# A router's small VectorE pieces moved behind a PSUM copy, a layer norm moved from ScalarE to VectorE, and a router's steps spaced apart

**Trace summary.** One profiled execution on the slowest core, in us unless ns is written; L12 is line 12 of the kernel. 1 busy time (PEld: TensorE's weight loads), 2 busy tenths in 40 slices (PEclk: granted clock), 3 DMA queues, 4 the chain that ended last, 5 costly groups with the idle time before them and its releaser, 6 DMA issues. The chain is left out here.

```text
span 1380.4 us, 30747 instructions
## 1 busy us (share of the span) xinstructions
PE 1164.6 (84%) x9252; PEld 971.9 (70%) x9252; DVE 988.0 (72%) x3637; ACT 859.1 (62%) x2301; POOL 719.0 (52%) x739
## 2 busy tenths in 40 slices
PE   2899999999999999999928999179878887379992
PEld 2677777777777777777727999147665666269992
DVE  6677787877778787777655676638886787646674
ACT  3588878787778878778724555167544555145551
POOL 2676668686776868677433666200120312536562
PEclk9999999999999999999958999679989898689996
DMA  7999995000000000000032222300000000122225
GB/s 236 216 215 217 211 210 99 2 17 2 13 6 5 13 1 17 1 12 8 10 141 68 75 69 63 128 0 1 7 21 7 24 11 17 37 67 73 73 67 187
DMA packets 116462, 91.33 MB, mean 66 GB/s; under 512 B 8859, under 2 KB 105134, under 8 KB 116064
## 3 DMA queue, kind: packets, MB, share of 16 engines
q1 hardware_dynamic: 103360, 67.38, 21.8%
q0 software_dynamic: 9120, 16.94, 3.7%
q10 hardware_dynamic: 3840, 5.27, 1.1%
HBM read 30.08 MB, written 61.37 MB: 66 GB/s over the span
## 5 line engine op out<-in xcount | busy, mean ns | idle before, releaser
L935 ACT ACTIVATE sc<-sc,mx 128x256 f32<-128x256 f32 x512 | 253.8, 500 | 0.4 <-DVE mx L1016 0.4
L1322 POOL DMA_INDIRECT yt<-yo,xt x156 | 163.3, 1047 | 131.8 <-DVE yo L1428 102.3
L1016 DVE CUSTOM_DVE_ANT_0 sc<-ps,masks 128x256 f32<-128x256 f32 x512 | 186.4, 421 | 50.7 <-PE ps L801 50.4
L1143 POOL TENSOR_TENSOR rot<-rot,sin 128x512 f32<-128x512 f32 x128 | 163.4, 1277 | 108.9 <-DVE rot L1024 108.0
L606 POOL DMA_INDIRECT xg<-r_xw,r_slot x128 | 128.2, 1002 | 165.4 <-DVE r_slot L583 133.0
L944 ACT COPY pT<-pt 128x512 f32<-128x512 f32 x256 | 139.5, 589 | 113.3 <-PE pt L810 113.3
L1382 ACT ACTIVATE hT<-ph,b 128x256 f32<-128x256 f32 x312 | 122.5, 476 | 93.9 <-PE ph L1345 93.8
L810 PE MATMUL pt<-ident,sc 128*128 128x128 f32 x1024 | 144.1, 281 | 14.4 <-DVE V L1036 13.0
L810 PEld LDWEIGHTS pt<-ident,sc 128*128 128x128 f32 x1024 | 109.8, 141 | 60.7 <-issue 43.0
L1363 PE MATMUL py<-w2s,hT 128*128 128x128 f32 x1248 | 152.3, 275 | 0.2
L1363 PEld LDWEIGHTS py<-w2s,hT 128*128 128x128 f32 x1248 | 146.2, 192 | 0.8 <-ACT hT L1382 0.8
(11 more groups left out here) (246 smaller groups left out, 2526.6 us busy)
## 6 DMA issues: line engine op xcount, KB each, us to landing
xg<-zeros SPq DMA_DIRECT2D x76, 520.0 KB, 9.7
xt<-xg SPq DMA_DIRECT2D x78, 130.0 KB, 2.1
got<-yt SPq DMA_DIRECT2D x8, 512.0 KB, 9.1
got<-yt ACTq DMA_DIRECT2D x6, 512.0 KB, 8.8
yt<-yo,xt POOLq DMA_INDIRECT x156, 2.3
xg<-r_xw,r_slot POOLq DMA_INDIRECT x128, 2.3
w<-in_w SPq DMA_DIRECT2D x1, 2048.0 KB, 8.5
out_x<-x SPq DMA_DIRECT2D x8, 256.0 KB, 4.8
```

What stands on the lines that cost most here:

```text
L935: nc.scalar.activation(sc[:, b, h, :], sc[:, b, h, :], ACT.Exp, scale=-1.0, bias=mx[:, b, h:h + 1], accum_out=ls[:, c % 2, b, h:h + 1]).th ...
L1016: nc.vector.tensor_tensor_reduce(sc[:, b, h, :], ps[:, h, (b % 2) * 2 * P:(b % 2 + 1) * 2 * P], masks[:, 0 if first else 1, :], -float(HD) ...
L1143: ch.mark(nc.gpsimd.tensor_tensor(rot[:, which, :], rot[:, which, :], s.sin[:, pos(v // CHUNKS)], ALU.mult))
L1322: nc.gpsimd.indirect_dma_start(out=s.yt, out_offset=bass.IndirectOffsetOnAxis(ap=xt[:, k, r, HID:HID + 1].bitcast(U32), axis=0), in_=yo[:, ...
```

**Old kernel.**

- median of 3 runs: 1380.97 us (1380.95 to 1381.19)
- profiled execution: 1382.15 us, span 1380.4 us
- TensorE matmul busy: 1164.6 us (84%)
- VectorE busy: 988.0 us (72%)
- ScalarE busy: 859.1 us (62%)
- TensorE busy in 240 to 300 us (window attention): 59.09 of 60 us
- TensorE busy in 300 to 360 us (window attention): 58.16 of 60 us
- TensorE busy in 1000 to 1060 us (full attention): 46.35 of 60 us
- one normalisation of a tile: first norm, VectorE, L333: 343 ns median
- the same in the second norm, ScalarE, L377: 483 ns median

**Reference program.**

```
x = x + window_attention(ln(x))   # 16 heads of 64, rope; each query sees 128 keys back and its own
x = x + moe(ln(x))                # router to 8 experts, top 2, gelu(h w1 + b1) w2 + b2, weighted sum
x = x + full_attention(ln(x))     # one head of 128; scores = triu(q k^T / sqrt(128)), zeros masked, softmax
x = x + moe(ln(x))                # the same weights again
```

**Change tried.** In the window attention `NORM`, `SUM` and `SLOTS` are issued after `turn_halves` and `keep_v` instead of ahead of them, and `keep_v(2)`, `keep_v(3)` and the first probabilities come ahead of the third K's halves. The second norm's tiles are normalised by VectorE (subtract mean, multiply) as in the first norm, ScalarE only copies xT; its spans are 1, 3 and 4 blocks instead of 3, 3 and 2. The fetch of the first block is one transfer on one queue instead of two on two; this holds for the last sums too. In the full attention the router's steps 2 to 6 of the first six blocks become 3, 4, 6, 7 and 8; for the last two blocks they stay.

```diff
--- before.py
+++ after.py
@@ -228,20 +228,15 @@
 def fetch_outputs(eng, s, got, blocks):
 
     parts = s.yt.rearrange("(r p t) d -> p r t d", r=TOPK, p=P)
-    for i, k in blocks:
+    for i in blocks:
         r = slice(i * SB_TILES, (i + 1) * SB_TILES)
-        eng.dma_start(got[:, k, r, :], parts[:, k, r, :]).then_inc(s.fetched[i], 16)
-
-
-BOTH = slice(0, TOPK)
-ON_SP = [(0, 0)] + [(i, BOTH) for i in range(1, NSB, 2)]
-ON_ACT = [(0, 1)] + [(i, BOTH) for i in range(2, NSB, 2)]
+        eng.dma_start(got[:, :, r, :], parts[:, :, r, :]).then_inc(s.fetched[i], 16)
 
 
 def combine(nc, ch, s, got, i, nth):
 
     r = slice(i * SB_TILES, (i + 1) * SB_TILES)
-    ch.eng.wait_ge(s.fetched[i], (32 if i == 0 else 16) * nth)
+    ch.eng.wait_ge(s.fetched[i], 16 * nth)
     for k in range(TOPK):
         ch.link(nc.vector.tensor_tensor(s.x[:, r, :], s.x[:, r, :], got[:, k, r, :], ALU.add))
 
@@ -256,8 +251,7 @@
 
     with ExitStack() as ctx:
         m = Memory(nc, ctx)
-        SPANS, XBUF = [(0, 3), (3, 6), (6, NSB)] if collect else [(0, 1), (1, 4), (4, NSB)], 4
-        shift = m.sb(f"shift{tag}", [P, TILES])
+        SPANS, XBUF = [(0, 1), (1, 4), (4, NSB)], 4
         stats = m.sb(f"stats{tag}", [P, TILES, 6])
         mean = m.sb(f"mean{tag}", [P, TILES])
         rstd = m.sb(f"rstd{tag}", [P, TILES])
@@ -275,21 +269,13 @@
         def span(n):
             return slice(SPANS[n][0] * SB_TILES, SPANS[n][1] * SB_TILES)
 
-        def var_ready(n):
-
-            return 2 * n if collect and n > 0 else n + 1
-
-        def shift_ready(n):
-
-            return min(2 * n + 3, 2 * len(SPANS))
-
         def normalised(i):
             return xn[:, i % XBUF, :, :]
 
         if collect:
             @block.sync
             def _(sp):
-                fetch_outputs(sp, s, got, ON_SP)
+                fetch_outputs(sp, s, got, range(0, NSB, 2))
 
         @block.vector
         def _(dve):
@@ -321,10 +307,6 @@
                 dve.wait_ge(S["std"], START + 2 * n + 2)
                 r = span(n)
                 refine(nc, ch.link, rstd[:, r], tmp[:, 0, r], tmp[:, 5, r], tmp[:, 1, r], tmp[:, 2, r])
-                if collect:
-                    nc.vector.scalar_tensor_tensor(shift[:, r], mean[:, r], -1.0, rstd[:, r],
-                                                   ALU.mult, ALU.mult).then_inc(S["var"], 1)
-                    return
                 for i in range(*SPANS[n]):
                     if i >= XBUF:
                         dve.wait_ge(S["tp"], START + i - XBUF + 1)
@@ -349,16 +331,11 @@
             if first:
                 load_on_act(act, s)
             if collect:
-                fetch_outputs(act, s, got, ON_ACT)
+                fetch_outputs(act, s, got, range(1, NSB, 2))
             functions(nc, EXP_LN)
-
-            def keep(i):
-                act.wait_ge(S["tp"], START + i + 1)
-                nc.scalar.copy(s.xT[:, i * SB:(i + 1) * SB], tp[:, i % 2, :]).then_inc(S["xT"], 1)
-
             for n in range(len(SPANS) + 1):
                 if n < len(SPANS):
-                    act.wait_ge(S["var"], START + var_ready(n))
+                    act.wait_ge(S["var"], START + n + 1)
                     inverse_root(nc, act, tmp[:, 5, span(n)], tmp[:, 0, span(n)], S["std"], START + 2 * n + 2)
                 if first and n == 0:
                     act.wait_ge(s.s_wqk, 32)
@@ -367,23 +344,10 @@
                 if first and n == 1:
                     act.wait_ge(s.s_wqkvo[0], 16)
                     nc.scalar.copy(s.wvh[:, :, :], s.wv[:, :, :]).then_inc(S["high"], 1)
-                if n > 0 and collect:
-                    act.wait_ge(S["var"], START + shift_ready(n - 1))
+                if n > 0:
                     for i in range(*SPANS[n - 1]):
-                        if i >= XBUF:
-                            act.wait_ge(S["tp"], START + i - XBUF + 1)
-                        for k in range(SB_TILES):
-                            t = i * SB_TILES + k
-                            ins = nc.scalar.activation(normalised(i)[:, k, :], s.x[:, t, :], ACT.Identity,
-                                                       bias=shift[:, t:t + 1], scale=rstd[:, t:t + 1])
-                        ins.then_inc(S["xn"], 1)
-                        if i > 0:
-                            keep(i - 1)
-                elif n > 0:
-                    for i in range(*SPANS[n - 1]):
-                        keep(i)
-            if collect:
-                keep(NSB - 1)
+                        act.wait_ge(S["tp"], START + i + 1)
+                        nc.scalar.copy(s.xT[:, i * SB:(i + 1) * SB], tp[:, i % 2, :]).then_inc(S["xT"], 1)
 
         @block.tensor
         def _(pe):
@@ -976,9 +940,9 @@
             for v in range(2):
                 read_q(v)
                 read_k(v, even)
-            read_k(2, pj[:, :])
             probabilities(0, 0)
             probabilities(0, 1)
+            read_k(2, pj[:, :])
             for u, sb, c, p in pairs():
                 after = (u, (2, 3)) if p == 0 else (u + 1, (0, 1))
                 more = after[0] < UNITS
@@ -1064,9 +1028,9 @@
             nc.vector.tensor_tensor(s.bo[:, :], s.bo[:, :], pout[:, 0, :], ALU.add).then_inc(S["res"], 1)
             maxima(0, 0)
             maxima(0, 1)
-            turn_halves(2, 1, pj[:, :])
             keep_v(2, odd)
             keep_v(3, even)
+            turn_halves(2, 1, pj[:, :])
             for u, sb, c, p in pairs():
                 if (c, p) == (0, 0) and sb > 0:
                     rt.begin(dve, sb - 1)
@@ -1077,19 +1041,19 @@
                 if routed(sb, c, p, STATS):
                     dve.wait_ge(S["res"], START + sb + 1)
                     rt.statistics(dve, sb - 1)
-                if routed(sb, c, p, NORM):
-                    rt.normalise(dve, sb - 1)
                 if routed(sb, c, p, CHOOSE):
                     rt.choose(dve, sb - 1)
-                if routed(sb, c, p, SUM):
-                    rt.accumulate(dve, sb - 1)
-                if routed(sb, c, p, SLOTS):
-                    rt.slots(dve, sb - 1)
                 if p == 0:
                     if u + 2 < UNITS:
                         turn_halves(u + 2, 0, pj[:, :])
                     if u + 4 < UNITS:
                         keep_v(u + 4, odd)
+                    if routed(sb, c, p, NORM):
+                        rt.normalise(dve, sb - 1)
+                    if routed(sb, c, p, SUM):
+                        rt.accumulate(dve, sb - 1)
+                    if routed(sb, c, p, SLOTS):
+                        rt.slots(dve, sb - 1)
                     if u > 0:
                         normalise(u - 1)
                     if c == 1 and sb > 0:
@@ -1504,7 +1468,9 @@
         def at(b, g, step):
 
             now = NCH * b + g
-            return [j for j in range(NSB) if ROUTE_AT[j] + step == now]
+            return [j for j in range(NSB) if ROUTE_AT[j] + (LATER[step] if j < NSB - 2 else step) == now]
+
+        LATER = (0, 1, 3, 4, 6, 7, 8)
 
         ROUTE_AT = [first[4 * j % BTILES + 4] + 1 + NCH * (j // 4) for j in range(NSB)]
         ROUTE_AT[3], ROUTE_AT[7] = NCH + 5, 2 * NCH + 2
```

**Estimate beforehand.** The window attention, about half of the span, was taken as bound by TensorE. Window and start, second norm and full attention summed as 1381.0 - 9.5 + 2.5 - 5 = 1369 us, range 1360 to 1376.

**Outcome.** Change in run time: +0.84%.

The changed kernel takes 1392.16 us in the median (1390.61 to 1394.76, 4 runs) against 1380.96 us before: ratio 1.0084, 95% interval [1.0066, 1.0101]. It is slower by 11.2 us, where 1369 us was forecast. The profiled execution took 1394.76 us, its span is 1392.7 us.

The account below looks back on a forecast made before the run.

Parts of the forecast that it names:

- the transposes are freed: Window attention: with three light router pieces put behind VectorE's copy of V, TensorE's second transposes can go.
- all of the 13.0 us: Window attention: TensorE's transposes stand idle 13.0 us for VectorE's copy of V, with the router pieces ahead of it.
- the reordered start: Start of the window attention: the new order gives perhaps 0.5 us more.
- needed 1.5 us later: Window attention: TensorE needs the now delayed product with the inverted sums about 1.5 us later.
- two thirds of the 13.0 us: Window attention: share of TensorE's wait for the V copy counted as gained, 9 us.
- the second norm: Norm ahead of the full attention: normalising moves to VectorE, the stage ends near 915 us, 2.5 us lost.
- The normalisations on VectorE: Second norm: VectorE gets 32 normalisations of 0.34 us, pipelined some 9 to 11 us.
- The late first block: Second norm: fetched by one queue while the second shares the engines, the first block lands perhaps 1.5 us later.
- the wider spacing of the second router: Full attention: a step more before the router's transposes removes most waiting for normalised tokens, up to 11 us; 5 us counted.
- the wait for the running sums: Full attention: TensorE's wait, 8.4 us over four blocks, mostly stays because the sums stay one step ahead of the count.
- The strongest way to a slower kernel: Delayed pieces stall the output projection, window gains nothing, later routing collides, norm loses 4 us: 1385 us; slower 0.05.

**Why the prediction was wrong.**

**The main cause.** Moving three router pieces of VectorE behind its copy of V made the kernel slower, because there they run beside GpSimd's products. With the pieces put back ahead and all else as changed the kernel took 1371.3 us, against 1392.2 with them moved. With the pieces left where the change put them, but GpSimd's sine product held back until the attention output `oT` was written, it took 1364.6 us. In the trace of the changed kernel a vector instruction on 128 x 4 numbers takes 1.12 us instead of 0.16 and ends with GpSimd's 1.28 us product; the piece of the router's norm takes 3.6 us instead of 1.7; `oT` stands behind it, and TensorE stalls 1.99 us before the output projection. This fits what the Trainium skill, in "SBUF — State Buffer", section "Who interferes with whom", says: a vector instruction with two SBUF inputs contends with a GpSimd instruction that reads SBUF, one in a two-port mode contends with GpSimd in any case, and the one that starts later waits until the other is done. The trace agrees in the durations (0.16 against 1.12 us) and in the common end (570.95 and 570.93 us).

**Step by step.**

- That the transposes are freed when the pieces go behind the copy was right. TensorE's 13.0 us of waiting for the copy went away, and VectorE no longer stood idle 0.9 us for ScalarE's root ahead of the norm piece.
- That the pieces stand ahead of the copy in all of the 13.0 us was a misreading. One wait of 3.3 us lies at the start of the window attention, where no piece runs; with the pieces put back and the reordered start kept, 9.7 us remained.
- That what the pieces now delay, the product `oT`, is needed 1.5 us later, so that two thirds of the 13.0 us (9 us) are gained, is the step that failed. It priced the pieces at what they took in their old place, where GpSimd was idle beside the norm piece. TensorE's wait for `oT` went from 1.9 to 21.4 us, and the stage lost 23.6 us behind its start instead of gaining 9. The trace of before already showed where GpSimd works: three products follow one another from 559.43 to 563.30 us, and V's copy, behind which the pieces were put, ends at 560.57. It also showed the price: the four running sums, on 128 x 8 numbers, took 1.80 us beside GpSimd and 0.77 us at the end of the stage, where it was idle:

```profile
588.08 1.80 DVE L558 TENSOR_TENSOR r_acc<-r_acc,r_both 128x8 f32<-128x8 f32 x4
...
710.67 0.77 DVE L558 TENSOR_TENSOR r_acc<-r_acc,r_both 128x8 f32<-128x8 f32 x4
```

- With GpSimd held the last score products come 6.3 us earlier than with the pieces ahead (673.63 against 679.98), where two thirds of the 9.7 us would be 6.5. That they agree so well is partly luck, as the hold brought a wait of its own (about 0.75 us in each of six blocks).
- No clock loss was counted. In four of the seven blocks the granted clock was full (2.4 GHz) until the stall and 0.58 to 0.71 on average in the three microseconds around and after the restart, so part of them ran at 1.2 GHz; 16 products took 1.98 us instead of 1.09. Such a block lost about 1.6 us beyond the stall, some 6 us in all. A fifth drop, to 0.50 behind a stall of 1.50 us, came at the end of the last block. It hits some blocks and not others, which may be why the changed kernel's runs spread over 4 us; that was not tested.
- For the reordered start 0.5 us was counted: the sign was right and the size too small. The first transposes had waited 3.26 us for the third and fourth V copies behind the third K's halves, and behind that wait the clock was 0.50 (52 to 54 us), where the changed kernel shows 1.00. With these copies first, the first `oT` came 3.5 us earlier.
- For the second norm a loss of 2.5 us was counted: it lost 0.5 us together with the experts. The normalisations on VectorE were counted at 9 to 11 us; they took about 8.5 us (4 in 1.11, 12 in 3.17 and 16 in 4.19 us). From the first addition to the next stage's first product the norm is 33.5 us, 1.0 less than before. The late first block, counted at 1.5 us, came: from the experts' first load to the first addition it is 152.1 us instead of 150.5.
- For the wider spacing of the second router a gain of 5 us in the full attention was counted, as less waiting of TensorE for the normalised tokens: the gain was 8.8 us, but this was not its source. That wait did fall, from 17.2 to 7.8 us over the stage, and the wait for the running sums stayed (23.9 and 23.3 us), both as forecast. But waits for ScalarE and VectorE took its place, and TensorE's idle time did not fall (60.9 us before, 62.1 after). The time came from the clock: the same 1262 matmuls were busy for 217.0 us instead of 227.0, at a mean granted clock of 0.92 instead of 0.87. With the spacing undone these were 226.2 us and 0.87, and the stage took 287.7 us against 279.1. As far as the reason goes, that the sign came out right was luck.
- The strongest way to a slower kernel, that the delayed pieces stall the output projection as long as V's copy had stalled TensorE, had the right place, but took the loss of the copy's gain for the whole; the stall itself was twice the old one (1.99 against 0.92 us) and brought the clock down.

Two growths are explained only in part: 0.36 us in half step (1,0), where TensorE waits 0.16 to 0.18 us for a copy of GpSimd, and 0.19 us in (6,1). No experiment separates them.

**What to carry to other kernels.**

Before a piece of vector work is moved, look at what GpSimd does in the new place: price the piece by rows in which it runs beside GpSimd, not by rows in which GpSimd is idle. An operation that starts GpSimd (here the shuffle that its product waits for) marks the point behind which small vector instructions may cost a microsecond each. If the order is wanted all the same, let GpSimd start later where it has slack: one more wait on GpSimd turned 1392 us into 1365 us. And when a wait is taken away, compare the engine's whole idle time and its clock too: in the full attention the wait went, the idle time stayed, and the clock gave the gain.

**What the hardware showed that was not expected.**

- A vector instruction on four numbers per partition took 0.98 to 1.21 us beside a 1.28 us GpSimd product, and 0.15 to 0.16 us with GpSimd idle. GpSimd's own products took 1.26 to 1.29 us in both cases.
- A stall of TensorE of 1.99 us, after ten microseconds at full clock with 9.69 of them busy, was followed by a granted clock of 0.64 and then 0.79 over 3 us each. Three stalls of the same kind brought no drop. With stalls of 0.92 us in the kernel before, the clock stayed at 1.00 in the same half step, and with stalls of 1.09 to 1.12 us, where the pieces stand behind `oT`, it was 1.00 over 120 to 600 us.
- In the full attention the same 1262 matmuls took 227.0 us at a mean granted clock of 0.87 and 217.0 us at 0.92, with 60.9 and 62.1 us of TensorE idle.
